# Another order of the same units on the even cores of a two-role kernel

### Which function is being tuned?

```python
x = x + mamba(_layernorm(x), W_in, conv_w, conv_b, W_xproj, W_dt, b_dt, A_log, D_param, W_out)
x = x + ffn(_layernorm(x), w1, s1, w2, s2, h1, sh1, h2, sh2, w3, s3)
x = x + attention(_layernorm(x), ...)
x = x + ffn(_layernorm(x), ...)

def mamba(x):
    x_b, z = jnp.split(x @ W_in, 2, axis=-1)
    xc = _silu(conv4(x_b) + conv_b)                    # causal, 4 taps
    proj = xc @ W_xproj                                # 8 + 16 + 16
    delta = jax.nn.softplus(proj[..., :8] @ W_dt + b_dt)
    h[t] = jnp.exp(delta[t] * A) * h[t-1] + delta[t] * B[t] * xc[t]   # 16 states x 256 channels
    y[t] = h[t] @ C[t] + D_param * xc[t]
    return (y * _silu(z)) @ W_out

def ffn(x):
    h = _silu(x @ w1.T * s1) * (x @ w2.T * s2)         # ternary weights, 512 hidden
    h = gelu(h @ h1.T * sh1)
    h = gelu(h @ h2.T * sh2)
    return h @ w3.T * s3
...
eff = 16
kn = _ln(key_t[:, :, :eff, :] @ lkw.T + lkb, lnd_w)
vi = value[:, :, :eff, :] @ lvw.T + lvb
for it in range(3):      # steps over the first 16 tokens, each on the outcome of the one before
    ...
```

### Which lines change?

The four lists of the even cores hold the same units in another order. SECOND is the same but for its line breaks. In the list of TensorE, the four warming products ahead of `M.cent` go behind `M.pz1`; `C.taps` comes ahead of `S.var`; `M.cent` goes between `S.pz1` and `S.pz0`; `N.xp` comes ahead of `A.B0`; and small units of S and T (`gp`, `vp`, `h`, `hh`, `qq`, `cq`, ...) stand more singly between the units of A and B.

```diff
 FIRST = {
     "pe": """
-S.cent S.var C.taps C.warm4 M.cent S.px1 S.px0 S.pz1 S.pz0 S.xp M.var S.dt1 S.dt0 S.B M.px0 M.px1 M.pz1 C.warm2 M.pz0 C.warm6
-M.xp C.warm1 C.warm4 M.dt0 M.dt1 S.C N.px1 N.px0 N.pz1 N.pz0 A.B0 A.C0 S.sum A.B1 A.C1 A.B2 A.C2 S.out N.xp A.B3 A.C3 N.dt0 A.B4
-A.sum0 A.C4 A.sum1 A.B5 S.fm0 N.dt1 S.fv0 C.count A.C5 C.warm107 A.B6 A.C6 S.gp1 S.vp0 S.vp1 S.gp0 A.sum2 A.B7 A.sum3 A.sum4
-A.C7 S.vp3 B.B0 A.sum5 B.C0 C.warm104 S.vp2 B.B1 S.gp2 B.C1 A.sum6 S.gp3 C.warm102 B.B2 A.sum7 B.C2 B.sum0 S.h0 B.B3 B.C3 S.h3
...
+S.cent C.taps S.var S.px1 S.px0 S.pz1 M.cent S.pz0 S.xp M.var S.dt1 S.dt0 S.B M.px1 M.px0 M.pz1 C.warm4 M.pz0 C.warm2 M.xp
+C.warm6 M.dt1 M.dt0 C.warm1 C.warm4 N.px1 S.C N.px0 N.pz1 N.xp A.B0 A.C0 S.sum A.B1 N.pz0 A.C1 A.B2 S.out A.C2 A.B3 A.C3 A.sum0
+A.B4 S.fm0 N.dt1 N.dt0 A.C4 S.fv0 A.sum1 A.B5 A.C5 C.warm107 C.count A.B6 A.sum2 S.gp1 S.vp0 S.gp0 A.C6 S.vp1 A.sum3 A.B7 A.C7
+A.sum4 B.B0 C.warm104 B.C0 A.sum5 B.B1 S.gp3 S.gp2 A.sum6 B.C1 S.vp3 A.sum7 S.vp2 B.B2 B.C2 S.h0 B.B3 C.warm102 B.C3 A.out B.B4
...
     "dve": """
-C.pick
-C.aneg C.conv S.norm C.wh0 S.bdr S.bhi S.blo C.wh1 C.wh2 S.re0 S.re1 M.norm S.dl S.dx S.sd0 C.wh3 S.sd1 S.su1 S.su0 M.bdr M.bhi
-M.blo S.ss0 S.ss1 M.dl S.sg0 S.sg1 M.dx A.u0 C.some A.scan0 S.y1 A.keep0 A.u1 S.y0 A.scan1 S.yz A.u2 A.keep1 A.scan2 N.bdr A.u3
...
+C.pick C.aneg C.conv S.norm C.wh0 S.bhi S.bdr S.blo C.wh1 C.wh2 M.norm S.re1 S.re0 S.dl S.dx S.sd0 C.wh3 S.sd1 S.su1 M.bdr M.bhi
+M.blo S.su0 S.ss0 S.ss1 M.dl S.sg1 S.sg0 M.dx N.bhi A.u0 C.some A.scan0 S.y1 A.u1 A.keep0 S.y0 A.scan1 S.yz A.keep1 A.u2 N.blo
...
     "pool": """
-T.bd0 T.qpad S.pad M.hist C.wl0 C.wl1 C.wl3 C.wl2 S.cut A.g0 A.g1 A.pa0 A.g2 T.bd2 A.g3 A.pa2 A.g4 A.pa4 A.g5 A.g6 A.pa6 A.g7
-B.g0 B.pa0 B.g1 B.g2 B.pa2 B.g3 A.ob B.g4 T.bd1 B.pa4 B.g5 B.g6 B.pa6 T.cgroup B.g7 T.kblk T.vblk0 T.vblk1 B.ob
+S.pad C.wl0 M.hist C.wl1 C.wl3 C.wl2 S.cut A.g0 A.g1 A.pa0 A.g2 A.pa2 A.g3 T.bd1 A.g4 A.pa4 A.g5 A.g6 A.pa6 T.qpad A.g7 B.g0
+B.pa0 B.g1 B.g2 B.g3 B.pa2 B.g4 A.ob T.cgroup B.g5 T.bd2 B.pa4 B.g6 B.pa6 B.g7 T.bd0 T.kblk B.ob T.vblk1 T.vblk0
 """,
```

More of the change, by code:

```diff
@@ L64 @@
[L64 to L67, removed]
@@ L68 @@
-T.pt2 T.att2 T.diff B.gp4 B.vp4 B.vp5 B.gp5 T.ow B.vp6 B.gp6 B.vp7 B.gp7 A.fm1 A.fv1 B.h4 B.h7 B.h6 A.vp4 A.gp4 A.vp5 A.gp5
-B.hh4 B.hh6 A.gp7 A.vp7 A.gp6 A.vp6 B.hh7 A.h4 A.h6 A.h7 B.dn1 A.hh4 A.hh7 A.hh6 A.dn1
+S.cent C.taps S.var S.px1 S.px0 S.pz1 M.cent S.pz0 S.xp M.var S.dt1 S.dt0 S.B M.px1 M.px0 M.pz1 C.warm4 M.pz0 C.warm2 M.xp
+C.warm6 M.dt1 M.dt0 C.warm1 C.warm4 N.px1 S.C N.px0 N.pz1 N.xp A.B0 A.C0 S.sum A.B1 N.pz0 A.C1 A.B2 S.out A.C2 A.B3 A.C3 A.sum0
+A.B4 S.fm0 N.dt1 N.dt0 A.C4 S.fv0 A.sum1 A.B5 A.C5 C.warm107 C.count A.B6 A.sum2 S.gp1 S.vp0 S.gp0 A.C6 S.vp1 A.sum3 A.B7 A.C7
@@ new lines @@
+A.sum4 B.B0 C.warm104 B.C0 A.sum5 B.B1 S.gp3 S.gp2 A.sum6 B.C1 S.vp3 A.sum7 S.vp2 B.B2 B.C2 S.h0 B.B3 C.warm102 B.C3 A.out B.B4
+B.sum0 S.h2 S.h3 B.C4 B.B5 B.sum1 B.C5 S.hh0 B.sum2 B.B6 B.sum3 B.C6 S.hh3 S.hh2 A.fm0 B.B7 S.dn0 A.fv0 T.co B.sum4 T.vo B.C7
+B.sum5 T.ci B.sum6 T.vi B.sum7 A.gp1 A.vp1 T.k T.v A.vp0 T.q A.gp0 T.kk T.vv A.gp3 A.vp3 A.vp2 A.gp2 T.ck B.out T.vk B.fm0 T.vit
+B.fv0 T.qq0 T.rep T.cq0 T.vq0 B.vp1 B.gp0 B.vp0 B.gp1 T.logit0 A.h0 B.vp3 B.gp2 T.pt0 B.gp3 B.vp2 T.att0 A.h2 T.qq1 A.h3 T.cq1
@@ L70 @@
+T.vq1 B.h0 T.logit1 B.h2 B.h3 A.hh0 B.hh0 B.hh3 T.pt1 B.hh2 T.att1 A.hh2 T.qq2 A.hh3 T.cq2 B.dn0 T.vq2 B.fm1 T.logit2 B.fv1
+A.dn0 T.pt2 B.gp5 T.diff B.vp5 B.gp4 B.vp4 T.att2 B.vp7 T.ow B.gp7 B.vp6 B.gp6 A.fm1 A.fv1 B.h4 B.h7 B.h6 A.gp5 A.vp4 A.vp5
+A.gp4 B.hh4 B.hh7 A.vp7 A.gp7 A.gp6 A.vp6 B.hh6 A.h4 A.h7 A.h6 B.dn1 A.hh4 A.hh6 A.hh7 A.dn1
 """,
     "act": """
-C.aexp S.sq S.ln S.rs S.sx1 S.sx0 S.sz1 M.sq S.sz0 M.ln S.ab0 S.ab1 M.rs S.se S.sl M.sx0 C.rest1 M.sx1 C.rest0 M.sz1 M.sz0
-S.exps C.rest3 M.ab0 M.ab1 M.re1 C.rest2 M.se M.re0 M.sl N.sx0 N.sx1 A.dec0 A.dec1 A.cc0 A.dec2 N.sz1 A.cc1 N.sz0 A.dec3 A.cc2
@@ L74 @@
[L74 to L81, removed]
+C.aexp S.sq S.ln S.rs S.sx1 S.sx0 S.sz1 M.sq S.sz0 M.ln M.rs S.ab1 S.ab0 S.se S.sl C.rest0 M.sx1 M.sx0 C.rest1 M.sz1 M.sz0
@@ new lines @@
+S.exps M.ab1 M.ab0 M.re1 M.se M.re0 M.sl N.sx1 C.rest2 C.rest3 N.sx0 N.sz1 A.dec0 A.cc0 A.dec1 A.dec2 N.sz0 A.cc1 A.dec3 A.cc2
+A.cc3 A.dec5 A.dec4 N.re1 S.fs0 N.re0 N.ab0 S.fl0 N.ab1 S.fr0 A.cc4 N.se N.sl A.dec7 A.cc5 A.dec6 S.si0 A.cc6 S.si1 A.cc7 B.dec0
+B.dec1 B.cc0 B.dec2 B.cc1 S.si3 S.si2 B.dec3 B.dec4 B.cc2 S.gt1 S.ge1 S.ge0 S.gt0 B.cc3 B.dec5 S.ge2 S.ge3 B.cc4 S.gt3 S.gt2
+B.dec6 B.cc5 B.dec7 S.gg1 S.gg0 B.cc6 S.gg2 A.fs0 S.gg3 A.fl0 T.sqo B.cc7 A.fr0 T.lno T.rso T.sqi T.lni T.rsi A.si1 A.si0 A.si3
@@ new lines @@
+A.si2 T.sqk T.lnk T.rsk B.fs0 B.fl0 B.fr0 T.sqq0 T.lnq0 T.rsq0 B.si0 B.si1 T.exp0 A.ge0 A.gt1 A.gt0 A.ge1 B.si2 B.si3 A.ge2
+A.gt2 T.sqq1 T.lnq1 T.rsq1 A.ge3 B.ge0 B.gt1 B.gt0 A.gt3 B.ge1 B.gt2 B.ge3 B.ge2 B.gt3 T.exp1 B.gg3 B.gg2 A.gg1 A.gg0 B.gg1
+B.gg0 A.gg2 A.gg3 T.sqq2 T.lnq2 T.rsq2 T.abs B.fs1 T.exp2 B.fl1 B.fr1 B.si5 B.si4 B.si7 B.si6 A.fs1 A.fl1 A.fr1 B.gt4 B.ge4
+B.ge5 B.gt7 B.ge6 B.gt5 B.gt6 B.ge7 A.si5 A.si4 A.si7 A.si6 B.gg6 B.gg5 B.gg4 A.ge4 A.gt5 A.ge5 A.gt4 A.gt6 B.gg7 A.ge7 A.ge6
@@ L82 @@
+A.gt7 A.gg5 A.gg4 A.gg6 A.gg7
 """,
     "dve": """
-C.pick
-C.aneg C.conv S.norm C.wh0 S.bdr S.bhi S.blo C.wh1 C.wh2 S.re0 S.re1 M.norm S.dl S.dx S.sd0 C.wh3 S.sd1 S.su1 S.su0 M.bdr M.bhi
-M.blo S.ss0 S.ss1 M.dl S.sg0 S.sg1 M.dx A.u0 C.some A.scan0 S.y1 A.keep0 A.u1 S.y0 A.scan1 S.yz A.u2 A.keep1 A.scan2 N.bdr A.u3
-A.keep2 S.res A.scan3 N.bhi A.u4 N.blo A.keep3 A.scan4 S.fn0 A.u5 A.keep4 S.fh0 A.scan5 S.fx0 C.known A.u6 A.keep5 N.dl A.scan6
-S.mu1 A.u7 A.keep6 N.dx A.scan7 S.mu0 B.u0 S.hi1 A.keep7 B.scan0 S.hi0 S.lo1 B.u1 S.mu2 B.scan1 S.lo0 S.hi2 B.u2 A.y1 S.mu3 A.y0
@@ new lines @@
+M.blo S.su0 S.ss0 S.ss1 M.dl S.sg1 S.sg0 M.dx N.bhi A.u0 C.some A.scan0 S.y1 A.u1 A.keep0 S.y0 A.scan1 S.yz A.keep1 A.u2 N.blo
+A.scan2 S.res A.keep2 A.u3 N.bdr A.scan3 A.u4 A.keep3 A.scan4 S.fn0 A.u5 A.keep4 S.fh0 A.scan5 S.fx0 C.known A.u6 N.dl A.keep5
+A.scan6 S.mu0 A.u7 A.keep6 N.dx A.scan7 S.mu1 B.u0 A.keep7 S.hi1 B.scan0 S.lo1 S.hi0 B.u1 B.scan1 S.lo0 S.mu3 S.mu2 A.y1 B.u2
+A.y0 S.hi3 S.hi2 S.lo3 S.lo2 B.scan2 A.yz B.u3 B.scan3 S.ll1 S.ll0 B.u4 B.scan4 S.ll3 S.ll2 B.u5 A.res B.scan5 B.u6 B.scan6 B.u7
@@ new lines @@
+S.fres0 B.scan7 T.no A.fn0 A.fh0 T.ni T.qa A.fx0 T.ka B.y0 B.y1 A.mu1 T.k T.v A.hi1 T.q A.mu0 T.kz B.yz A.hi0 T.vi A.lo1 B.res
+A.mu2 A.lo0 A.hi2 T.nk T.visb T.qz0 B.fn0 B.fh0 T.vrep B.fx0 T.nq0 A.mu3 A.hi3 T.mx0 B.mu0 T.sub0 B.mu1 A.lo2 A.lo3 T.sm0 T.rc0
+T.prb0 T.ptc0 A.ll0 T.atc0 B.hi0 T.qc0 T.qz1 B.mu3 B.mu2 B.hi1 B.lo0 B.hi2 B.hi3 B.lo1 A.ll1 B.lo2 T.nq1 B.lo3 T.mx1 B.ll0 A.ll2
+A.ll3 B.ll1 T.sub1 B.ll2 B.ll3 T.sm1 T.rc1 T.prb1 T.ptc1 T.atc1 T.qc1 T.qz2 B.fres0 T.nq2 T.df1 T.mx2 T.sub2 T.sm2 T.rc2 T.prb2
@@ L97 @@
+B.fn1 B.fh1 B.fx1 T.ptc2 A.fres0 T.ma T.lim T.brk T.old T.kp B.mu5 T.atc2 T.sel B.mu4 T.xatt B.hi5 B.lo5 B.mu7 B.hi4 B.mu6 B.lo4
+B.hi6 B.hi7 B.lo6 B.lo7 A.fn1 A.fh1 B.ll4 A.fx1 B.ll5 B.ll6 B.ll7 A.mu5 A.mu4 A.hi5 A.hi4 A.lo5 A.lo4 A.mu7 A.mu6 A.hi6 A.hi7
+A.lo6 A.lo7 A.ll4 A.ll5 A.ll6 B.fres1 A.ll7 A.fres1
 """,
     "pool": """
-T.bd0 T.qpad S.pad M.hist C.wl0 C.wl1 C.wl3 C.wl2 S.cut A.g0 A.g1 A.pa0 A.g2 T.bd2 A.g3 A.pa2 A.g4 A.pa4 A.g5 A.g6 A.pa6 A.g7
-B.g0 B.pa0 B.g1 B.g2 B.pa2 B.g3 A.ob B.g4 T.bd1 B.pa4 B.g5 B.g6 B.pa6 T.cgroup B.g7 T.kblk T.vblk0 T.vblk1 B.ob
+S.pad C.wl0 M.hist C.wl1 C.wl3 C.wl2 S.cut A.g0 A.g1 A.pa0 A.g2 A.pa2 A.g3 T.bd1 A.g4 A.pa4 A.g5 A.g6 A.pa6 T.qpad A.g7 B.g0
@@ L124 @@
     "dve": """
[L125 to L134, removed]
+C.pick C.wh0 P.norm C.conv C.wh1 C.wh2 M.norm C.wh3 P.bhi P.bdr P.blo P.re0 M.bhi M.blo C.aneg M.bdr P.re1 P.dl P.R0 P.R1 M.dl
+P.dx M.dx A.u0 P.acc1 C.some P.acc0 A.scan0 P.acc2 A.u1 P.acc3 P.acc4 A.scan1 P.acc6 P.acc5 A.keep1 A.keep0 P.V7 P.acc8 P.acc7
+A.u2 N.bhi A.scan2 P.acc10 N.bdr P.acc9 A.u3 N.blo P.acc11 A.scan3 P.acc12 A.keep2 P.V15 A.u4 P.acc15 P.acc14 P.acc13 A.keep3
+A.scan4 N.dl A.u5 A.keep4 A.scan5 N.dx A.u6 A.keep5 A.scan6 A.u7 A.keep6 A.scan7 B.u0 A.keep7 B.scan0 B.u1 B.scan1 A.y0 B.u2
+A.y1 B.scan2 A.yz B.u3 C.known B.scan3 A.res B.u4 B.scan4 B.u5 A.fn0 B.scan5 A.fh0 A.fx0 B.u6 B.scan6 B.u7 B.scan7 A.mu1 A.mu0
+A.mu3 A.hi1 A.hi0 A.lo1 A.lo0 A.mu2 A.hi3 A.hi2 A.lo3 A.lo2 B.y0 B.y1 B.yz B.res A.ll0 A.ll1 A.ll2 A.ll3 B.fn0 B.fh0 B.fx0
+A.fres0 B.mu1 B.mu0 B.hi0 B.lo0 B.hi1 B.mu3 B.lo1 B.hi3 B.mu2 B.lo3 B.hi2 B.lo2 A.fn1 A.fh1 A.fx1 B.ll3 B.ll0 B.ll1 B.ll2 A.mu5
+A.mu4 A.hi5 A.hi4 A.lo5 A.lo4 B.fres0 A.mu7 A.mu6 A.hi7 A.lo7 A.hi6 A.lo6 B.fn1 B.fh1 B.fx1 A.ll4 A.ll5 A.ll6 A.ll7 B.mu4 B.mu5
+B.hi4 B.hi5 B.lo4 B.lo5 B.mu6 B.mu7 B.hi6 B.hi7 B.lo6 B.lo7 B.ll4 B.ll5 B.ll6 B.ll7 A.fres1 B.fres1
 """,
```

### What does the profiler show before the change?

One profiled execution on the slowest core, in us unless ns is written; L12 is line 12 of the kernel. 1 busy time (PEld: TensorE's weight loads), 2 busy tenths in 40 slices (PEclk: granted clock), 3 DMA queues, 4 the chain that ended last, 5 costly groups with the idle time before them and its releaser, 6 DMA issues.

```text
span 213.2 us, 2904 instructions; the slowest of 8 cores (199.0 to 213.2 us)
## 1 busy us (share of the span) xinstructions
PE 185.2 (87%) x941; PEld 146.0 (68%) x941; DVE 135.0 (63%) x302; ACT 138.4 (65%) x275; POOL 70.4 (33%) x50
## 2 busy tenths in 40 slices
PE   6699998989499799787989979987799989899980
PEld 6359787869353694546937745765798976689970
DVE  0130790887999769999798956738726216958300
ACT  2404729979965786978457834757879465797730
POOL 0132665000486656884837780260000000000000
PEclk9655559879655757998579799969979969999998
DMA  3994000000000000000000000000000000000011
GB/s 77 308 365 125 0 3 0 0 2 5 0 0 0 0 0 0 3 0 2 2 0 0 5 0 0 0 0 3 2 0 3 0 0 0 5 0 0 0 32 32
DMA packets 1977, 5.17 MB, mean 24 GB/s; under 512 B 227, under 2 KB 867, under 8 KB 1956
## 3 DMA queue, kind: packets, MB, share of 16 engines
q1 hardware_dynamic: 1956, 4.92, 7.3%
HBM read 4.66 MB, written 0.26 MB: 23 GB/s over the span
## 4 chain that ended last, share of the span: by engine, by line
PE 39%; DVE 9%; ACT 5%; issue 2%; DVEq 0%; ACTq 0%
PE PS L1244 38%; DVE U L950 1%; ACT L599 1%; DVE EP L1024 1%; ACT cs L704 1%; DVE front L985 1%; ACT EP L735 1%; DVE PS L928 1%; DVE fb L1034 1%; DVE EP L1053 0%; ACT fa_t L735 0%; DVE fa L1034 0%; DVE fb L1029 0%; DVE one_role L1125 0%; DVE front L995 0%
## 5 line engine op out<-in xcount | busy, mean ns | idle before, releaser
L523 POOL TENSOR_TENSOR U<-U,cs 128x1024 f32<-128x1024 f32 x16 | 38.6, 2414 | 35.9 <-DVE carried L955 24.7
L599 ACT ACT_TABLE_LOAD x33 | 42.3, 1283 | 3.1 <-DMA role_sb<-role 2.6
L1244 PE MATMUL PS<-U,M 128*128 128x512 f32 x48 | 29.2, 732 | 1.7 <-DVE front L985 1.7
L694 ACT ACTIVATE A<-front,a_neg 128x256 f32<-128x256 f32 x64 | 27.0, 497 | 0.1
L1244 PE MATMUL PS<-front_rounded,pick 96*128 96x256 f32 x64 | 20.7, 423 | 6.0 <-ACT cs L704 5.0
L1244 PE MATMUL PS<-fb,WH 128*128 128x256 f32 x160 | 23.8, 303 | 1.8 <-DVE EP L1024 1.6
L1244 PEld LDWEIGHTS PS<-fb,WH 128*128 128x128 f32 x160 | 21.9, 209 | 3.2 <-DVE EP L1024 2.4
L928 DVE TENSOR_TENSOR PS<-front,PS 128x512 f32<-128x512 f32 x32 | 20.7, 690 | 4.5 <-PE PS L1244 4.1
L1244 PEld LDWEIGHTS PS<-front_rounded,pick 96*128 96x128 f32 x64 | 13.0, 244 | 14.6 <-issue 14.2
L1244 PE MATMUL PS<-fa,WH 128*128 128x256 f32 x160 | 22.6, 288 | 0.1
L950 DVE TENSOR_TENSOR_SCAN U<-A,carried,PS 128x256 f32<-128x256 f32 x32 | 21.3, 728 | 0.4
(11 more groups left out here) (187 smaller groups left out, 303.8 us busy)
## 6 DMA issues: line engine op xcount, KB each, us to landing
U<-fmats SPq DMA_DIRECT2D x4, 640.0 KB, 8.8
M<-mats SPq DMA_DIRECT2D x1, 704.0 KB, 12.9
M<-mats SPq DMA_DIRECT2D x1, 360.0 KB, 5.9
x_extra<-extra SPq DMA_DIRECT2D x1, 256.0 KB, 4.9
x_own<-own SPq DMA_DIRECT2D x1, 256.0 KB, 5.1
outT<-EP SPq DMA_DIRECT2D x2, 128.0 KB, 2.8
w_in<-w_x SPq DMA_DIRECT2D x1, 128.0 KB, 4.8
t_rep<-rep SPq DMA_DIRECT2D x1, 128.0 KB, 12.4
```

What stands on the lines that cost most here:

```text
L523: ended(pool.tensor_tensor(u, u, c, ALU.mult), h)
L599: act.preload_act_table_set({"ln": "natural_log_exp_and_others", "silu": "silu_and_others", "gelu": "gelu_and_others"}[name])
L694: ended(act.activation(A[:, (MIX[h].before + p) % NA, d, s, :], FRONT[FRONT_OF[h]].dl[:, d, :], ACT.Exp, scale=a_neg[:, d, n:n + 1]), h)
L1244: return te.matmul(out, w, x, start=start, stop=stop, **kw)
```

### What were the times without the change?

| what | before |
|---|---|
| time, median of 3 runs | 213.41 us (210.88 to 213.46) |
| the profiled execution: its own time | 214.8 us |
| its span, slowest core (core 4) | 213.2 us |
| spans of the other even cores 0, 2, 6 | 204.9, 211.4, 204.2 us |
| spans of the odd cores | 199.0 to 200.9 us |
| busy on core 4: TensorE / ScalarE / VectorE / GpSimd | 185.2 / 138.4 / 135.0 / 70.4 us |
| mean granted TensorE clock, core 4 | 0.821 |

### Did it help?

Faster: a run takes 4.6% less time than it did.

The changed kernel takes 202.86 us (median of 4 runs, 202.37 to 205.83), the kernel before 213.38 us: a ratio of 0.954 with a 95% interval of 0.946 to 0.962, so it is 4.6% faster.

The account below looks back on a forecast made before the run. The prediction took the even cores to set the span, with VectorE's scans binding after the opening, then wide feed-forward products. Terms of -1.5, +1.0, +0.5 and about -1 us gave -1 us in sum; predicted 212.0 us, likely 206 to 217.5.

Parts of the forecast that it names:

- TensorE's order matters little in the scan stretch, since VectorE binds: After the opening, VectorE's scans bind for a while (busy 9.00 of 9.00 us in one window), so TensorE order matters little.
- About -1 us of small waits saved in the middle and the tail: Middle and tail: finer mixing of the units saves small waits, about -1 us.
- The opening comes out near zero: Opening: about -1.5 us for the earlier S piece, +1.0 us for a gap, +0.5 us for N.xp.
- an earlier start: Opening: the taps' broadcast moves ahead of S.var, so the short piece S comes earlier, about -1.5 us.
- a new gap: Opening: TensorE loses the 3.99 us of filling work while VectorE makes the convolution weights, +1.0 us.
- N.xp moved forward: Opening: N.xp now stands ahead of the first scan, +0.5 us.
- The late input that cools the clock is not touched: Opening, core 4: S's first product waits 2.42 us for input, then the clock is 0.50; the change leaves this alone.
- the strongest way to the other side: Opening: the gap keeps even cores' clocks low, losing 3.99 us and about 1 more: 218.5 us; slower by over 2%: 0.22.

### Why was the prediction wrong?

The prediction was 212.0 us, between 206 and 217.5 us; the kernel took 202.9 us. The forecast's terms add up to -1 us, which from 213.4 us is 212.4 us; the gap to 212.0 us has no term. Its direction, faster, came true in the main by luck: none of these terms is the clock.

**The main cause.** The change makes TensorE do the same products at the higher clock for more of the time. On the even cores the products' busy time fell from 181.4 to 164.8 us (means of four cores) and the span from 208.4 to 194.2 us, while TensorE's idle time rose from 27.0 to 29.4 us: in sum no waiting was saved. That the clock is a cause and not a by-product is shown in the tail: the old order with ten unread products put into the waits of the attention, so that the clock dropped once and not three times on core 0, shortened the tail by 2.5 us with more work and nothing reordered. In the scan stretch two runs show it. With the new order in the opening alone, one even core had the clock low for 10.2 us of that stretch and the other three for 26.6 to 27.0 us; same lists, same launch, and the stretch took 65.7 us there and 70.3 us on the others. And moving one unit in the opening (the sixteen 64-column products of S.C, behind the first half of N's convolution), with the scan stretch's own order untouched, took 5.3 us off that stretch, while the opening grew by 2.7 us: seven unread products in it took 1.72 and not 3.19 us, and VectorE's wait of 1.74 us behind them was gone (core 6). The order by itself gives a smaller part: with the new order in the tail alone, TensorE's idle time there fell from 13.9 to 12.4 us.

**"TensorE's order matters little in the scan stretch, since VectorE binds".** This step failed the most: it put at nothing what measured 5.2 us. It rested on one window, 90 to 99 us, in which VectorE was busy throughout. Over the whole stretch VectorE was busy 66 of 72 us, and from 69 to 74 us on core 6 only 3.26 of 5.00 us, with TensorE fully busy at a granted clock of 0.50. The stretch fell from 71.8 to 66.6 us with the change, and to 66.8 us with the new order there alone.

**"About -1 us of small waits saved in the middle and the tail".** Too small, and of the wrong kind. The tail alone fell from 89.6 to 84.7 us, by 4.4 us less busy time and 0.6 us less idle time. The rows for it were there: three stretches at 0.50 in core 0's tail of the kernel before.

**"The opening comes out near zero".** The three terms named, an earlier start, a new gap and N.xp moved forward, summed to nothing; measured, the opening fell from 47.0 to 43.0 us, about 1 us of which on core 4 is an input that came earlier (first product at 5.98 and not 6.85 us). Kernels with the old opening gave 43.9 to 47.6 us and with the new one 42.0 to 43.0 us, so the gain is about 1 to 5.6 us. The term that was mis-sized is the earlier start, counted at 1.5 us: on core 4 S's convolution began at 12.00 and not 15.50 us. The new gap did come, 1.00 us of waiting for the convolution's weights, as forecast.

**"The late input that cools the clock is not touched", and the strongest way to the other side.** The forecast took a late input for what cools TensorE's clock in the opening, and named as the way to a slower kernel (218.5 us) a gap, where the warming products and M.cent had stood, that keeps the clock low. The late input can't be the whole reason. On core 2 of the kernel before, in the same execution, the first product of S had waited only 0.35 us, and the sixteen 64-column products of S.B took 3.62 us there (from 22.18 us on), at the lower level, as on core 4; on cores 0 and 6 they took 1.97 us. So the opening parts core 4 from core 0, as the forecast said (50.4 and 43.6 us), but by how long the clock stays low, and this the change did touch. The clock was low at the gap after the change: S's convolution took 3.65 us on core 0, against 1.90 us before. But it came back sooner: on core 4 the sixteen products of S.B took 3.62 us before (from 23.67 us on) and 1.97 us after (from 20.61 us on). With the old order up to S.B they took 3.62 us on six of the twenty even cores profiled, with the new one on none of twelve. So the cost that the way to a slower kernel counts on was there, and smaller than what the rest gave.

More work in the waits of the tail kept the clock up: with the ten unread products put there it was 0.97, and 0.92 to 0.94 before. The Trainium skill, page "TensorE: Matmul & The Clock Gate", section "What's actually happening", has activity release the throttle, and the trace agrees. But the clock also fell without idle time: on core 6 of the kernel before no wait of TensorE is on record from 28.4 to 40.9 us, and yet the clock was low from 36.5 to 39.9 us, behind the first of these groups. The table in that section of the Trainium skill has idle time bring the lower level back; here trace and page differ, and the measurement decides.

```profile
33.75 1.97 PE L1244 MATMUL PS<-one_role_rounded,pick 96*128 96x64 f32 x16
35.56 5.39 PE L1244 MATMUL PS<-front,WC 128*128 128x256 f32 x16
```

**What the forecast left out.** The odd cores, whose lists are unchanged, took 199.0 to 200.9 us in the profile before. They are the floor of this change: the even cores gained 13.4 us, the kernel 10.5 us, and an odd core now ends last. The range stopped at 206 us, above that floor, for no reason that a row gave.

**What stays open.** How the gain splits among the three parts: with the new order only in the opening, only in the scans or only in the tail the even cores gained 7.2, 7.5 and 3.5 us, with all of it 13.4 us. And what in the new order keeps the clock up: that narrow and wide products stand in turn fits the tail, but it is not shown. With the sixteen 64-column products of S.C put back to their old place in the changed kernel, a wait there grew from 0.68 to 1.74 us, while the sixteen instructions of N's convolution right behind them kept the higher clock (3.70 us).

### What carries over to other kernels?

Split a span into stages and set TensorE's busy time for the same products beside its idle time: if a reorder moves the busy time, as here by 16.6 us, read the granted clock stage by stage, since a count of waits misses it. Before calling an engine off the path from one full window, read every window of the stage, above all those in which the granted clock is low. Cores that run the same lists in one launch are an experiment at no cost: where their clocks differ, compare their stages. And name the floor that the untouched cores set before giving a range.

### What did the runs show of the hardware?

- TensorE's clock fell to 0.50 while the engine was busy without a recorded wait, behind sixteen 64-column products; the wide products that followed took 5.39 us for sixteen instructions and not 3.70 us. Behind 16-column and 64-column products with waits of 0.28 and 0.58 us between them, another sixteen took 3.47 us and not 1.98 us.
- Ten products that nobody reads, 20 instructions in waits of the tail, took 2.5 us off it, and the tail's clock was 0.97 and not 0.92 to 0.94.
- Cores with the same lists in one launch had different clocks: 0.92 on one even core and 0.81 on another in the same stretch, which took 65.67 and 70.26 us.
- A granted clock of 1.00 early in a core's span can mean that no record had come yet: with 1.00 shown, the taps took 3.78 us on core 4 and 1.98 us on core 0.
